# Batch 1's attention values ahead of the router input, and gates as a high and a low half through one transposed tile

**Profile.** One profiled execution on the slowest core, in us unless ns is written; L12 is line 12 of the kernel. 1 busy time (PEld: TensorE's weight loads), 2 busy tenths in 40 slices (PEclk: granted clock), 3 DMA queues, 4 the chain that ended last, 5 costly groups with the idle time before them and its releaser, 6 DMA issues.

```text
span 111.0 us, 1506 instructions
## 1 busy us (share of the span) xinstructions
PE 105.3 (95%) x431; PEld 65.6 (59%) x431; DVE 90.4 (81%) x216; ACT 56.4 (51%) x106; POOL 37.9 (34%) x55
## 2 busy tenths in 40 slices
PE   5999999799999999999999999999999999999990
PEld 2553433557575766577666746666666666666640
DVE  0597987967999899268999997888977888788871
ACT  4133675957979272995489524227622442223300
POOL 1162999699099719960460000004000000000000
PEclk9999999999999999999999999999999999999999
DMA  2868990000002877504100039895354320000002
GB/s 67 292 172 283 326 337 24 3 6 0 0 0 76 280 278 281 142 15 120 60 0 0 3 70 256 220 299 155 113 187 139 100 86 0 0 0 0 0 0 94
DMA packets 8551, 12.44 MB, mean 112 GB/s; under 512 B 1072, under 2 KB 3904, under 8 KB 8544
## 3 DMA queue, kind: packets, MB, share of 16 engines
q1 hardware_dynamic: 8256, 12.05, 35.8%
q10 hardware_dynamic: 288, 0.32, 0.8%
HBM read 11.77 MB, written 0.59 MB: 111 GB/s over the span
## 4 chain that ended last, share of the span: by engine, by line
PE 92%; ACT 3%; DVE 1%; issue 1%; DVEq 0%; ACTq 0%
PE bank L1101 24%; PE bank L1061 14%; PE bank L1062 14%; PE bank L1065 13%; PE bank L890 5%; PE bank L944 3%; PE bank L935 2%; PE bank L923 2%; PE bank L1053 2%; PE bank L951 2%; PE bank L914 1%; PE bank L904 1%; PE bank L1041 1%; PE bank L973 1%; ACT pr L744 1%; ACT xh L769 1%
## 5 line engine op out<-in xcount | busy, mean ns | idle before, releaser
L794 ACT ACTIVATE ge<-bank,b_sb 128x512 f32<-128x512 f32 x32 | 21.8, 683 | 30.3 <-PE bank L1065 30.3
L1061 PE MATMUL bank<-xh,w1h 128*128 128x512 f32 x64 | 34.8, 544 | 0.0
L1101 PE MATMUL bank<-sg,w_sb 128*128 128x512 f32 x62 | 31.4, 593 | 0.0
L1062 PE MATMUL bank<-xh,w1l 128*128 128x512 f32 x64 | 25.5, 398 | 0.0
L1065 PE MATMUL bank<-xlo,w1h 128*128 128x512 f32 x64 | 25.3, 395 | 0.0
L626 DVE SCALAR_TENSOR_TENSOR sg<-ge,pg 128x512 f32<-128x512 f32 x31 | 22.0, 711 | 1.2 <-ACT ge L794 1.0
L599 DVE TENSOR_SCALAR bt<-bank,b1p 128x512 f32<-128x512 f32 x24 | 18.0, 748 | 5.5 <-PE bank L1065 5.5
L1061 PEld LDWEIGHTS bank<-xh,w1h 128*128 128x128 f32 x64 | 12.1, 189 | 8.4 <-DVE bt L599 3.4
L1062 PEld LDWEIGHTS bank<-xh,w1l 128*128 128x128 f32 x64 | 12.1, 189 | 6.5 <-issue 5.0
L616 DVE SCALAR_TENSOR_TENSOR pg<-bt,gates 128x512 f32<-128x512 f32 x23 | 15.7, 683 | 0.0
L1101 PEld LDWEIGHTS bank<-sg,w_sb 128*128 128x128 f32 x62 | 11.6, 188 | 4.3 <-issue 1.7
(11 more groups left out here) (111 smaller groups left out, 118.9 us busy)
## 6 DMA issues: line engine op xcount, KB each, us to landing
gates<-gate_rows SPq DMA_DIRECT2D x29, 256.0 KB, 4.2
w_sb<-in_w SPq DMA_DIRECT2D x4, 512.0 KB, 6.7
w_sb<-in_w SPq DMA_DIRECT2D x4, 256.0 KB, 7.0
x_sb<-in_x SPq DMA_DIRECT2D x2, 256.0 KB, 3.5
out<-o_sb SPq DMA_DIRECT2D x1, 256.0 KB, 3.5
out<-o_sb SPq DMA_DIRECT2D x2, 128.0 KB, 1.8
cx<-in_ctx ACTq DMA_DIRECT2D x1, 160.0 KB, 3.4
pk<-in_first ACTq DMA_DIRECT2D x1, 148.5 KB, 4.0
```

The costliest lines, as they stand in the source:

```text
L794: nc.scalar.activation(ge[n % NS][:], HA[n % 2][:], ACT.Gelu_apprx_sigmoid, bias=b1_sb[:, n % E:n % E + 1]).then_inc(ge_made, 1)
L1061: nc.tensor.matmul(dst[:], high, xh[:, b], start=True, stop=False)
L1062: nc.tensor.matmul(dst[:], low, xh[:, b], start=False, stop=False)
L1101: nc.tensor.matmul(ACC[b][:], w2_sb[:, e], sg[n % NS][:], start=False, stop=last, skip_group_check=True).then_inc(down_done, 1)
```

**Starting point.**

- median of 3 runs: 112.74 us (112.72 to 113.69)
- the profiled execution: its time, its span: 112.83 us, 111.0 us
- TensorE (PE) busy: 105.3 us, 95%
- VectorE (DVE) busy: 90.4 us, 81%
- ScalarE (ACT) busy: 56.4 us, 51%
- GpSimd (POOL) busy: 37.9 us, 34%
- share of PE in the chain that ended last: 92%
- granted PE clock: 1.00 in every stretch

**Reference program.**

```python
x = x + attention(layernorm(x), ctx)            # 16 heads of 8, 32 keys
xn = rmsnorm(layernorm(x)) * norm_scale
logits = xn @ wg + bg
vals, idx = top_k(logits, 4)
gate_full = einsum('tke,tk->te', one_hot(idx, 16), softmax(vals))
h = einsum('th,ehd->etd', xn, w1) + b1
s = a * sigmoid(1.702 * a) * (b + 1)            # a: even columns of h, at most 7; b: odd, clipped to +-7
y = einsum('eti,eih->eth', s, w2) + b2
out = x + einsum('eth,te->th', y, gate_full)
```

**Modification.**

- `values(1, g)` goes from after `odd_half(2)` to before the router input's transposes; `shift(5)` to `shift(7)` and the exponentials of batch 1 come earlier, weight casts of ScalarE and one warm-up product give way.
- The gate tile is 128 columns wide per token tile, zero but for four groups of 16: the gates, their high half twice, their low half. One transposition then gives `gX`, with the halves at partitions 32, 64 and 96. VectorE makes the halves in two more instructions; ScalarE copies `gX` as well as `gT`.
- `bias_term` is one fp32r product of `gX` with `b2x` (high, low and high halves of b2 at the same partitions); `spread_gates(e)` is one fp32r product of `gX` with a column of `pick`, instead of four fp32 transpositions.
- The gates are transposed after `up(2)`, and spread for expert 0 after `up(3)`.
- `add_bias(0)` of GpSimd is cut in two; its first half goes ahead of the first `spread_maximum`, and GpSimd also clears the gate tile and makes `b2x` and `pick`.

```diff
+    GH, GH2, GL = SQ, 2 * SQ, 3 * SQ
# gpsimd
+            nc.gpsimd.tensor_tensor(pick[:], ident[:, GH:GH + E], ident[:, GL:GL + E], ALU.add).then_inc(pick_made, 1)
             power(2)
+            pool.wait_ge(rows_in, 32)
+            add_bias(0)
             spread_maximum(0)
...
             spread_maximum(5)
-            pool.wait_ge(rows_in, 32)
-            add_bias(0)
+            add_bias(1)
             spread_maximum(6)
             spread_maximum(7)
...
             power_12(0)
+            power_12(1)
...
-            power_12(1)
             for e in range(4):
                 split(e)
-            add_bias(1)
+            add_bias(2)
+            pool.wait_ge(shifted_psum, B * G)
+            for b in range(B):
+                nc.gpsimd.memset(gate[:, b], 0.0).then_inc(gate_set, 1)
+            pool.wait_ge(b2_in, 48)
+            nc.gpsimd.tensor_copy(b2x[:], b2_sb[:]).then_inc(b2x_made, 1)
+            pool.wait_ge(b2x_made, 1)
+            nc.gpsimd.tensor_tensor(b2x[GH2:GH2 + E], b2_sb[GH2:GH2 + E], b2x[GH2:GH2 + E].bitcast(FP32),
+                                    ALU.subtract).then_inc(b2x_made, 1)
# vector, weigh(b)
-                nc.vector.tensor_reduce(gate[:, b], og[:].rearrange("p (t k) e -> p t e k", t=T),
-                                        AX.X, ALU.add).then_inc(gate_made, 1)
+                nc.vector.tensor_reduce(gate[:, b, :, 0:E], og[:].rearrange("p (t k) e -> p t e k", t=T),
+                                        AX.X, ALU.add).then_inc(gate_sum, 1)
+                dve.wait_ge(gate_sum, b + 1)
+                nc.vector.tensor_copy(gate[:, b, :, GH:GL].rearrange("p t (h c) -> p t h c", h=2)[:, :, :, 0:E]
+                                      .bitcast(FP32R), gate[:, b, :, 0:E].unsqueeze(2).to_broadcast([P, T, 2, E])
+                                      ).then_inc(gate_high, 1)
+                dve.wait_ge(gate_high, b + 1)
+                nc.vector.tensor_tensor(gate[:, b, :, GL:GL + E], gate[:, b, :, 0:E], gate[:, b, :, GH:GH + E],
+                                        ALU.subtract).then_inc(gate_made, 1)
# scalar
             def gates(b):
                 act.wait_ge(gT_psum, b + 1)
+                nc.scalar.copy(gX[:, b], GTP[b][:]).then_inc(gX_made, 1)
                 nc.scalar.copy(gT[:, b], GTP[b][0:E, :]).then_inc(gT_made, 1)
...
-            upper(0)
+            below(0)
             choice(0)
             nc.scalar.preload_act_table(ACT.Gelu_apprx_sigmoid)
             activate(0)
+            above(0)
+            activate(1)
+            gates(0)
             high_half(14)
             high_half(15)
-            gates(0)
-            activate(1)
# tensor, spread_gates(e) and bias_term(b)
-                for t in range(T):
-                    last = nc.tensor.transpose(GB[e][:, t * P:(t + 1) * P],
-                                               gate[:, 0, t, e:e + 1].to_broadcast([P, P]), ident)
-                last.then_inc(gb_psum, 1)
+                nc.tensor.matmul(GB[e][:], pick[:, e:e + 1].to_broadcast([P, P]), gX[:, 0], start=True,
+                                 stop=True).then_inc(gb_psum, 1)
...
-                nc.tensor.matmul(ACC[b][:], b2_sb[:], gT[:, b], start=True, stop=False, skip_group_check=True)
+                nc.tensor.matmul(ACC[b][:], b2x[:], gX[:, b], start=True, stop=False, skip_group_check=True)
# tensor, the order
-            for g in SHIFTS[0:G]:
+            for g in SHIFTS[0:G - 1]:
                 denominator(0, g)
             shift(4)
+            denominator(0, SHIFTS[G - 1])
+            shift(5)
             for g in SHIFTS[0:G]:
                 values(0, g)
-            shift(5)
             add_x(0)
+            shift(6)
             add_x(1)
             combine(0)
-            shift(6)
+            shift(7)
             combine(1)
-            shift(7)
             for g in range(G):
                 denominator(1, g)
+            for g in range(G):
+                values(1, g)
             transpose_xn(0)
             pe.wait_ge(x1_kept, 1)
-            warm_up(2, 4)
+            warm_up(1, 4)
...
             up(0)
             up(1)
-            odd_half(2)
-            for g in range(G):
-                values(1, g)
+            up(2)
+            transpose_gates(0)
+            up(3)
             spread_gates(0)
-            transpose_gates(0)
-            even_half(2)
-            up(3)
             spread_gates(1)
             spread_gates(2)
             bias_term(0)
```

More of the change, by code:

```diff
@@ L106, in build @@
         row_sb = sb("row_sb", [P, D + E])
-        b2_sb = sb("b2_sb", [E, D])
+        b2_sb = sb("b2_sb", [P, D])
+        b2x = sb("b2x", [P, D], FP32R)
+        pick = sb("pick", [P, E], FP32R)
         w1_sb = sb("w1_sb", [D, E * W1])
@@ L140, in build @@
         mx = sb("mx", [P, B, G, NB])
-        mxd = sb("mxd", [P, G, N], FP32R)
+        with nc.sbuf_tensor("mxd", [P, G, N], FP32R) as mxd:
+            pass
+        gate = sb("gate", [P, B, T, P])
+        gX = sb("gX", [P, B, N], FP32R)
         pr = sb("pr", [P, B, G, N])
@@ L177, in build @@
         og = sb("og", [P, T * K, E])
-        gate = sb("gate", [P, B, T, E])
         gT = sb("gT", [E, B, N])
@@ L248, in build @@
         gate_made = sem("gate_made"); gT_psum = sem("gT_psum"); gT_made = sem("gT_made")
+        gate_set = sem("gate_set"); b2_set = sem("b2_set"); b2x_made = sem("b2x_made"); pick_made = sem("pick_made")
+        gate_sum = sem("gate_sum"); gate_high = sem("gate_high"); gX_made = sem("gX_made")
         gates_out = [sem(f"gates_out{b}") for b in range(B)]
@@ L287, in _ @@
                     sp.dma_start(b1_sb[:], b1).then_inc(b1_in, 16)
-                    sp.dma_start(b2_sb[:], b2).then_inc(b2_in, 16)
+                    sp.wait_ge(b2_set, 1)
+                    for row in (GH, GH2, GL):
+                        sp.dma_start(b2_sb[row:row + E], b2).then_inc(b2_in, 16)
             def broadcast_gate(n):
@@ L316, in _ @@
             nc.gpsimd.memset(half[:], -0.5).then_inc(half_set, 1)
+            nc.gpsimd.memset(b2_sb[:], 0.0).then_inc(b2_set, 1)
             nc.gpsimd.memset(two_l[:], 2.0 * LIMIT).then_inc(two_l_set, 1)
@@ L335, in spread_maximum, with add_bias @@
                                         ALU.mult).then_inc(mxd_pool, 1)
[L337 to L340, removed]
+            def add_bias(i):
+                b, lo, hi = NORM_STEPS[i]
+                if b == 0:
                     pool.wait_ge(xl_made, T)
-                nc.gpsimd.tensor_tensor(x_sb[:, b], x_sb[:, b],
-                                        row_sb[:, 0:D].unsqueeze(1).to_broadcast([P, T, D]),
+                pool.wait_ge(xl1_made, T)
+                nc.gpsimd.tensor_tensor(x_sb[:, b, lo:hi], x_sb[:, b, lo:hi],
+                                        row_sb[:, 0:D].unsqueeze(1).to_broadcast([P, hi - lo, D]),
                                         ALU.add).then_inc(xb_made, 1)
@@ L397, in _ @@
             nc.gpsimd.tensor_scalar(lmb[:], b1_sb[:, E:2 * E], -1.0, LIMIT, ALU.mult, ALU.add).then_inc(lmb_made, 1)
-            power_12(1)
             for e in range(4):
                 split(e)
-            add_bias(1)
+            add_bias(2)
[7 more added lines that the diff above has]
+                                    ALU.subtract).then_inc(b2x_made, 1)
+            pool.wait_ge(b2x_made, 2)
             pool.wait_ge(gate_made, 1)
@@ L498, in residual_1 @@
                 dve.wait_ge(wo_psum, len(NORM_STEPS))
-                dve.wait_ge(xb_made, B)
+                dve.wait_ge(xb_made, len(NORM_STEPS))
                 nc.vector.tensor_tensor(x1[:, 1], WO[1][0][:].rearrange("p (t c) -> p t c", c=D), x_sb[:, 1],
@@ L591, in weigh @@
                 dve.wait_ge(og_made, b + 1)
-                nc.vector.tensor_reduce(gate[:, b], og[:].rearrange("p (t k) e -> p t e k", t=T),
-                                        AX.X, ALU.add).then_inc(gate_made, 1)
+                dve.wait_ge(gate_set, b + 1)
+                nc.vector.tensor_reduce(gate[:, b, :, 0:E], og[:].rearrange("p (t k) e -> p t e k", t=T),
[7 more added lines that the diff above has]
+                                        ALU.subtract).then_inc(gate_made, 1)
             def upper(n):
@@ L797, in upper, with below @@
             def upper(n):
-                i = ON_SCALAR.index(n)
+                below(n)
+                above(n)
+            def below(n):
                 act.wait_ge(hb_psum, n + 1)
@@ L804, in upper, with above @@
                                      scale=-1.0).then_inc(below_made, 1)
-                act.wait_ge(below_made, i + 1)
+            def above(n):
+                act.wait_ge(below_made, ON_SCALAR.index(n) + 1)
                 nc.scalar.activation(bt[n % NS][:], bt[n % NS][:], ACT.Relu, bias=two_l[:], scale=-1.0
@@ L824, in _ @@
                 exponential(n)
-            for e in range(3):
-                high_half(e)
[L827 to L837, removed]
+            exponential(4)
+            high_half(0)
```

(32 more changed lines are left out.)

**After the run.** Slower: a run takes 0.89% more time than it did.

The changed kernel takes 114.06 us (median of 17 runs, 113.70 to 114.60) beside 113.06 us for the kernel before on the same chips (17 runs): ratio 1.0089, interval 1.0074 to 1.0104. It is about 1.0 us slower, where 1.4 us less was forecast.

The account below looks back on a forecast made before the run. TensorE was taken to bound the kernel: up to 3.3 us saved, waits leaving some 0.6 us at batch 1's output projection, plus 0.8 us from the second bias term, about 1.4 to 1.5 us; 111.3 us, range 110.0 to 112.4.

Parts of the forecast that it names:

- what leaves it there shortens the run: First up to last down product: TensorE hardly waits, so removing its work saves time, together up to 3.3 us.
- the 0.6 us of gain left at batch 1's output projection: Projection starts near 36.5 us instead of 36.92, behind a later division, leaving only some 0.6 us of gain there.
- The price of the second bias term: After batch 1's output projection: the second bias term as a single fp32r product adds 0.8 us of gain, undisturbed.
- ScalarE's last exponential about 1 us earlier: Before batch 1's denominators: new order pays for batch 1's values (1.0 us), first up product starts within 0.4 us of before.
- the strongest counter-case: Values delay router input 1.0 us, longer gate chain starves TensorE, then VectorE by 2.5 us: 113.2 us; slower by over 1%: 0.07.
- The gates about 0.4 us longer: After the gates' reduction: two more VectorE instructions with handovers, about 0.4 us; TensorE waits half a microsecond at the transposition.
- VectorE's first gating about 1 us later: First spread waits for transposition, ScalarE copy and up(3); gating about 1 us later, bias, first down product, batch 1's division follow.

Follow-up runs that it names:

- the gates' part alone: The changed kernel without its attention part: gates in halves stay, the attention's order is that of the kernel before; 113.64 us beside 113.25, ratio 1.0006.

**Why the prediction was wrong.**

The main cause: the change saved TensorE time ahead of a point that VectorE's queue sets, and made the path through VectorE 1.8 us longer. Times here are counted from the first scores product of each trace, since the start-up ahead of it differs between executions. VectorE began the moments (the statistics) of batch 1's router input at 32.32 us instead of 30.54, the down product of the fifth step, down(4), followed 6.30 us later in both kernels, and from there to the end the changed kernel gained back only 0.74 us: 1.78 - 0.74 = 1.04 us of loss, beside 1.0 us measured (114.06 us against 113.06, ratio 1.0089).

**The step that failed: "what leaves it there shortens the run", and with it the 0.6 us of gain left at batch 1's output projection.** Between the first up product and the second down product TensorE was relieved of 2.5 us (1.0 of values, 0.75 of spreads, 0.8 of bias), yet that stretch took 13.37 us instead of 13.09: all of it became waits. The forecast let the output projection start near 36.5 us instead of 36.92 (by these two times 0.4 us are gained, not 0.6); it started 0.97 us later than before, and down(4) 1.78 us later. A busy share of 95% and a chain that lay to 92% on TensorE did not show that another path was as long. In the kernel before, VectorE waited just 0.46 us for batch 1's projection before the residual that precedes the moments, and TensorE started the even half of up(7) 0.05 us after the gelu that frees its bank and 0.25 us after its own product before, close to its usual pace of 0.23: both paths arrived together. The forecast had followed the late VectorE as far as the projection and then took its lateness for slack. That lateness went on to the moments, to GpSimd's scales, to ScalarE's normalisation and so to the gelu, for which TensorE now waited 0.54 us.

**The price of the second bias term: right, but not "undisturbed".** In the chain that ended last it takes 0.23 us, as the last spread takes 0.24. Its step, from down(11) to down(12), became 1.0 us shorter (2.50 us instead of 3.51), 0.2 more than forecast. Just before it, from down(9) to down(11), 0.26 us were lost (5.66 us instead of 5.40); there batch 1's gates are made with the same two more VectorE instructions, and without these the loss was gone. So the end follows down(4) by 60.10 us instead of 60.84, and the 0.74 us come near the forecast partly by luck.

**ScalarE's last exponential about 1 us earlier, so that the router input stays in place: wrong.** It came 0.14 us later, and the first up product 0.81 us later, where at most 0.4 was forecast. The change puts batch 0's fourth denominator behind the fifth shift in TensorE's queue. That shift did not wait for GpSimd, which had made its operand 0.75 us before. In a row with the others the fourth denominator ends 0.49 us after the third (they overlap: eight products of 0.59 us took 2.00 us together). Behind the shift, which started only as the third came to its end, it ended 1.41 us after the third. VectorE's inversion, which needs the fourth denominator, started 0.92 us later, and with it batch 0's division, its output projection and the shift queued behind that projection. With this denominator put back alone, the inversion was where it had been, the first up product 0.68 us earlier, and the kernel went from a ratio of 1.0089 to 1.0022. What was left of the attention's new order, with batch 1's values, which the strongest counter-case blamed with 1.0 us, then cost 0.13 us at this place.

**The gates about 0.4 us longer: too small, and not undone later.** From the first up product to ready gates it took 5.29 us instead of 4.39. The two VectorE instructions are 0.5 us of that; without them the moments came 0.56 us earlier and the ratio fell to 1.0008. Nearly all the rest, 0.39 us, VectorE lost ahead of them, beside work of GpSimd (last section).

**VectorE's first gating about 1 us later: right in kind, too small as a total.** It came 2.60 us later: 0.81 us from the late first up product, 0.90 us from the gates, and 0.89 us from the place of the first spread. The spread behind the transposition, ScalarE's copy and the fourth step left VectorE idle for 0.92 us. With the first spread back ahead of the fourth step in the dearer form of four transpositions, gating started 0.9 us earlier, the moments 0.51 us, and the ratio was 1.0021. Of the 2.60 us, 0.82 were made up until the moments, 0.46 of them by the wait for the projection, which was gone.

**The counter-case named the right chain with the wrong weight.** A longer gate chain that "starves TensorE and then VectorE" stood there at 113.2 us, together with values that delay the router input by 1.0 us; a kernel slower by over 1% got a chance of 7%. What it lacked was a sum of VectorE's own queue up to batch 1's moments. With the denominator and the first spread both put back, 112.97 us were measured beside 113.29 us (ratio 0.9966, interval 0.9945 to 0.9987): the two delays add on one path, and the change less these two is a gain of 0.4 us, about half of what the second bias term alone was to give.

Left open: each trace is one execution, and for three kernels it shows 0.2 to 0.4 us more time against the kernel before than the runs do: 0.5 us of loss with the gates' part alone, where the runs give 0.1 (interval -0.3 to 0.4); 0.5 with the first spread put back, where they give 0.2 (0.0 to 0.4); and a gain of 0.1 with both repairs, where they give 0.4 (0.1 to 0.6). Why the denominators overlap one another and the shift does not overlap with them is not shown here.

**What to carry to other kernels.**

Before you count TensorE time as saved, ask which instruction far behind it is released last, and add up that instruction's own queue; here the moments of batch 1, 6.3 us ahead of the fifth down product in all eight traces, told when it would come. When products are reordered, look at what each product that now stands further back releases: one denominator that adds 0.5 us to a row of its kind, put behind a single shift, let VectorE start 0.92 us later and cost about 0.8 us at the end. A cheaper form of a product is no gain if its operand takes one more trip through another engine on the path that is already full.

**What had not been expected of the hardware.**

A small VectorE instruction was held by GpSimd to the end of GpSimd's instruction. The timeline of GpSimd in the changed kernel, in the choice of the experts:

```profile
28.00 1.30 POOL L352 TENSOR_TENSOR x_sb<-x_sb,row_sb 128x512 f32<-128x512 f32 x1
29.23 1.00 POOL L416 MEMSET gate<- 128x512 f32 x2
```

And that of VectorE:

```profile
28.79 0.55 DVE L582 TENSOR_TENSOR td<-top 128x16 f32<-128x16 f32 x1
...
29.96 0.30 DVE L589 CAST idf<-idx 128x16 f32<-128x16 uint32 x1
```

The subtraction of 16 elements took 0.55 us and ended at 29.33, as GpSimd's addition ended at 29.30. In the kernel before it took 0.32 us and ended at 27.64, with the same addition ending at 27.61; with the gates' part alone, where it began 0.12 us before the addition's end, it took 0.17 us. In each of the seven traces in which it began earlier than that, it ended 0.03 us after the addition; batch 1's subtraction, with GpSimd idle, took 0.17 to 0.18 us. The cast took 0.30 us and ended with GpSimd's clearing of the gate tile (30.26 and 30.23 us); before, with GpSimd idle, 0.17 us. Not every GpSimd instruction holds it: batch 1's cast, beside a GpSimd power of 2.93 us, took 0.17 us.

The Trainium skill, page "SBUF — State Buffer", section "Who interferes with whom", says that a VectorE instruction with two SBUF inputs contends with a GpSimd instruction that reads SBUF, and that the port pair which they share is an exclusive lock. The subtraction's ends in these traces agree. The cast has one input and the clearing reads none, so this rule does not speak of them, and what held the cast stays open.
